# Attention and feed-forward block on eight cores: the order of small steps around the dense products

**Profile.** One profiled execution on the slowest core, in us unless ns is written; L12 is line 12 of the kernel. 1 busy time (PEld: TensorE's weight loads), 2 busy tenths in 40 slices (PEclk: granted clock), 3 DMA queues, 4 the chain that ended last, 5 costly groups with the idle time before them and its releaser, 6 DMA issues.

```text
span 103.1 us, 1783 instructions; the slowest of 8 cores (101.1 to 103.1 us)
## 1 busy us (share of the span) xinstructions
PE 88.3 (86%) x664; PEld 61.1 (59%) x664; DVE 64.9 (63%) x143; ACT 68.2 (66%) x93; POOL 17.3 (17%) x28
## 2 busy tenths in 40 slices
PE   4968989999999999999892999899999969996430
PEld 3736857858888888878661764456565636552110
DVE  2485258998768995442506777847869693545520
ACT  5004198799987657566409758999999969990000
POOL 4036073900399800000000000000000000000000
PEclk9999999999999999999999589999999999999955
DMA  2799994000000315000000055003150544001000
GB/s 78 161 233 301 327 347 190 0 6 0 3 0 0 126 78 203 3 0 0 0 0 0 6 203 202 2 6 145 59 203 16 192 161 147 6 20 40 25 21 14
DMA packets 3692, 9.09 MB, mean 88 GB/s; under 512 B 352, under 2 KB 1248, under 8 KB 3424
## 3 DMA queue, kind: packets, MB, share of 16 engines
q1 hardware_dynamic: 3680, 8.94, 25.6%
HBM read 4.22 MB, written 0.52 MB: 46 GB/s over the span
## 4 chain that ended last, share of the span: by engine, by line
PE 60%; DVE 12%; DMA 11%; ACT 6%; issue 6%; SPq 1%; DVEq 0%
PE bank L604 26%; PE bank L680 10%; DMA small<-in_small 6%; PE bank L617 5%; PE bank L662 5%; DMA mid_hi<-rows 5%; PE bank L648 4%; PE bank L585 3%; PE bank L696 3%; DVE hf L263 3%; ACT probs L512 2%; DVE up_lo L271 2%; PE bank L687 2%; DVE o_tok L356 1%; ACT probs L476 1%
## 5 line engine op out<-in xcount | busy, mean ns | idle before, releaser
L512 ACT ACTIVATE probs<-bank,shift 128x1024 f32<-128x1024 f32 x32 | 33.0, 1120 | 3.3 <-PE bank L662 3.0
L680 PE MATMUL bank<-probs,v_aug 128*32 128x256 f32 x256 | 16.9, 384 | 0.4
L494 ACT ACTIVATE bank<-bank,small 128x512 f32<-128x512 f32 x16 | 10.4, 652 | 10.3 <-PE bank L604 10.3
L604 PE MATMUL bank<-up_hi,w_hi 128*128 128x512 f32 x32 | 12.8, 401 | 0.2 <-DVE up_lo L271 0.2
L604 PE MATMUL bank<-mid_hi,w_hi 128*128 128x512 f32 x32 | 12.8, 401 | 0.0
L604 PE MATMUL bank<-up_lo,w_hi 128*128 128x512 f32 x32 | 12.6, 395 | 0.0
L604 PE MATMUL bank<-mid_lo,w_hi 128*128 128x512 f32 x32 | 12.6, 395 | 0.0
L283 DVE TENSOR_TENSOR up_lo<-bank,up_hi 128x512 fp32r<-128x512 f32 x8 | 5.5, 692 | 10.3 <-ACT up_hi L503 10.2
L680 PEld LDWEIGHTS bank<-probs,v_aug 128*32 128x32 f32 x256 | 7.1, 109 | 5.3 <-issue 1.1
L552 PE MATMUL bank<-mid_lo 128*128 128x512 f32 x20 | 7.0, 510 | 1.5 <-DVE mid_lo L224 1.5
L604 PEld LDWEIGHTS bank<-up_hi,w_hi 128*128 128x128 f32 x32 | 6.0, 188 | 2.2 <-DVE up_lo L271 0.6
(11 more groups left out here) (81 smaller groups left out, 144.7 us busy)
## 6 DMA issues: line engine op xcount, KB each, us to landing
raw<-in_weights SPq DMA_DIRECT2D x2, 1024.0 KB, 11.9
mid_hi<-rows SPq DMA_DIRECT2D x4, 512.0 KB, 3.1
xn_hi<-rows SPq DMA_DIRECT2D x2, 512.0 KB, 2.9
xn_lo<-rows SPq DMA_DIRECT2D x2, 512.0 KB, 2.9
rows<-in_x SPq DMA_DIRECT2D x2, 256.0 KB, 3.1
raw<-in_weights SPq DMA_DIRECT2D x1, 512.0 KB, 6.9
y_sum<-in_xT SPq DMA_DIRECT2D x1, 512.0 KB, 11.2
out_T<-y_sum SPq DMA_DIRECT2D x3, 128.0 KB, 2.8
```

The costliest lines, as they stand in the source:

```text
L494: nc.scalar.activation(hidden_bank(n), hidden_bank(n), ACT.Gelu, scale=scales[:, (2 + layer) * KB + b:(2 + layer) * KB + b + 1]).then_inc( ...
L512: nc.scalar.activation(probs[:, n % E_RING, half].rearrange("p g m -> p (g m)"), score_slot(2 * n + half).rearrange("p g n -> p (g n)"), A ...
L604: last = nc.tensor.matmul(hidden_bank(n), w_hi[:, at + i * HID:at + i * HID + P], h[:, u, i], start=(i == 0 and part == 0), stop=(i == KB ...
L680: last = nc.tensor.matmul(out, v_aug[:, s % 2, h, c, g], probs[:, n % E_RING, g // 2, g % 2, c * POS:(c + 1) * POS], start=(c == 0), stop= ...
```

**Starting point.**

- time, median of 3 executions: 106.55 us (lowest 106.24)
- the profiled execution: 104.88 us
- its span on the slowest core (core 2): 103.1 us
- spans of the 8 cores: 101.1 to 103.1 us
- granted TensorE clock, mean of core 2: 0.957
- TensorE busy / ScalarE busy / VectorE busy / GpSimd busy: 88.3 / 68.2 / 64.9 / 17.3 us
- chain that ended last, by engine: PE 60%, DVE 12%, DMA 11%, ACT 6%, issue 6%

**Reference program.**

```python
xn = layernorm(x)                                  # x: 32 x 256 x 128
q = xn @ wq.T + bq                                 # keys and values are the same q
scores = einsum('hbqd,hbkd->hbqk', qh, qh) / sqrt(128)   # 16 heads of width 8
attn = softmax(scores) @ qh, then @ wu.T + bu
h = silu(xn @ w1.T * s1) * (xn @ w2.T * s2)        # 128 -> 512, ternary weights
h = gelu(h @ h1.T * t1)                            # 512 -> 512
h = gelu(h @ h2.T * t2)                            # 512 -> 512
x + attn + h @ w3.T * s3                           # 512 -> 128
```

**Modification.** Six things are reordered; no arithmetic is removed. ScalarE makes the rounded copy of a hidden activation right after its own GELU, where before it made it after the next unit's. The two whole copies of the normalised input leave the front of ScalarE's list, and `q_product` moves from the gate products to behind `hidden` 1 and 2. The remainders of gate units 0 and 1 go from VectorE to GpSimd. Peak, shift, values and their copies move one to two hidden units earlier. The judging of weight sections 2 and 3 and the raising of the flag move from attention to hidden units 8 to 14. `down(1)` now waits for the flag.

```diff
 # GpSimd
             round_gate_weights()
             round_weights(1)
+            gated_low(0)
+            gated_low(1)
             round_weights(2)
-            pool.wait_ge(sem["gated_low_done"], UNITS)
             q_low(0)
...
 # VectorE
             normalise(1)
-            xn_low(1)
             for k in range(UNITS):
                 gate(k)
-                if 3 <= k < UNITS - 1:
-                    gated_low(k - 3)
-            add_bias_q(0)
-            gated_low(4)
-            add_bias_q(1)
-            gated_low(5)
-            gated_low(6)
-            gated_low(7)
+                if k == 0:
+                    xn_low(1)
+                if k == 4:
+                    gated_low(2)
+                if k == 5:
+                    gated_low(3)
+            for k in range(KB, UNITS):
+                gated_low(k)
             for n in range(2 * UNITS):
+                if n == 1:
+                    add_bias_q(0)
                 if n == 2:
+                    add_bias_q(1)
+                if n == 3:
                     judge_weights(0)
...
+                if n == 8:
+                    judge_weights(3)
+                if n == 9:
+                    largest_norms()
                 if n == 10:
-                    largest_norms()
+                    judge_weights(2)
+                    worst_low_bits()
+                if n == 11:
+                    peak_score()
                 if n == 13:
-                    peak_score()
-                if n == 15:
                     shift()
                     values_out(0)
+                if n == 14:
+                    raise_flag()
                     values_out(1)
                 hidden_low(n)
             turn(2)
             add_feed_forward(0)
             turn(3)
             add_feed_forward(1)
-            judge_weights(2)
             for s in range(SUBS):
...
-                if s == FLAG_SUB - 1:
-                    judge_weights(3)
-                    worst_low_bits()
-                if s == FLAG_SUB:
-                    raise_flag()
                 add_attention(s)
...
 # ScalarE
             xn_high(0)
             round_silu_weights()
-            xn_high(1)
-            xn_whole(0)
             for k in range(UNITS):
                 silu(k)
                 if k == 0:
-                    xn_whole(1)
-                if 3 <= k < UNITS - 1:
-                    gated_high(k - 3)
+                    xn_high(1)
+                if 2 <= k < 2 + KB:
+                    gated_high(k - 2)
             act.wait_ge(sem["tables_loaded"], 1)
             load_table(ACT.Gelu)
-            for k in range(4, UNITS):
+            for k in range(KB, UNITS):
                 gated_high(k)
+            xn_whole(0)
             for n in range(2 * UNITS):
                 gelu(n)
-                if n >= 1:
-                    hidden_high(n - 1)
-                if n < TILES:
-                    q_high(n)
-                if n == TILES:
+                if n < 2 * UNITS - 1:
+                    hidden_high(n)
+                if n == 0:
+                    xn_whole(1)
+                if n == 2:
+                    q_high(0)
+                if n == 3:
+                    q_high(1)
+                if n == 5:
                     round_pick()
...
 # TensorE
             def down(u):
                 if u == 0:
                     pe.wait_ge(sem["w_rounded"], 2 * KB + 1)
                     pe.wait_ge(sem["shift_ready"], 1)
+                else:
+                    pe.wait_ge(sem["flag_ready"], 1)
                 pe.wait_ge(sem["v_out"], u + 1)
...
             for k in range(UNITS):
                 up(k)
-                if k == 1:
+                if k == 0:
                     flip_inputs(1)
-                if k == 2:
-                    q_product(0)
-                if k == 4:
-                    q_product(1)
             for n in range(2 * UNITS - 1):
                 hidden(n)
+                if n == 1:
+                    q_product(0)
+                if n == 2:
+                    q_product(1)
+                if n == 10:
+                    flip_largest()
                 if n == 12:
-                    flip_largest()
-                if n == 14:
                     spread_peak()
                     values(0)
+                if n == 13:
+                    flip_worst()
                     values(1)
```

More of the change, by code:

```diff
@@ L71 @@
 RING = 4
-FLAG_SUB = 4
 STORES = (0, 2), (2, 4), (4, 6), (6, 7), (7, 8)
@@ L124, in project_area @@
         return sub_bank(s)[:, 2 * P:3 * P]
-    worst_area = sub_bank(FLAG_SUB)[:, 3 * P:4 * P]
     with nc.Block() as block:
@@ L208, in q_low, with gated_low @@
                                         ALU.subtract).then_inc(sem["q_low_done"], 1)
+            def gated_low(k):
+                pool.wait_ge(sem["gated_high_done"], k + 1)
+                high, low = up_hi[:, k // KB, k % KB], up_lo[:, k // KB, k % KB]
+                nc.gpsimd.tensor_tensor(low, hf[:, k], high.bitcast(F32), ALU.subtract).then_inc(sem["gated_low_pool"], 1)
             round_gate_weights()
             round_weights(1)
+            gated_low(0)
+            gated_low(1)
             round_weights(2)
-            pool.wait_ge(sem["gated_low_done"], UNITS)
             q_low(0)
@@ L268, in gated_low @@
                 dve.wait_ge(sem["gated_high_done"], k + 1)
-                dve.wait_ge(sem["gated"], k + 1)
                 high, low = up_hi[:, k // KB, k % KB], up_lo[:, k // KB, k % KB]
@@ L317, in raise_flag @@
                 dve.wait_ge(sem["worst_flipped"], 1)
+                dve.wait_ge(sem["v_done"], 2)
                 dve.wait_ge(sem["peak_done"], 1)
-                nc.vector.tensor_reduce(out=mem["peak"][:, 1:2], in_=worst_area[0:1], axis=AX.X, op=ALU.max).then_inc(sem["flag_steps"], 1)
+                nc.vector.tensor_reduce(out=mem["peak"][:, 1:2], in_=flip_area(1)[0:1], axis=AX.X, op=ALU.max).then_inc(sem["flag_steps"], 1)
                 nc.vector.tensor_scalar(parts[:, 0:1], mem["peak"][:, 0:1], LARGEST_EXPONENT / SCORE_SCALE, None, ALU.is_le).then_inc(sem["flag_steps"], 1)
@@ L347, in values_out @@
                     dve.wait_ge(sem["o_flipped"], s - 1)
-                if s == FLAG_SUB + 2:
-                    dve.wait_ge(sem["worst_flipped"], 1)
                 nc.vector.tensor_copy(v_aug[:, s % 2].rearrange("p h c g v -> p (h c g) v")[:, :, 0:HD],
@@ L601, in hidden @@
                     if b == 0:
-                        pe.wait_ge(sem["low_done" if layer else "gated_low_done"], u * KB + i + 1)
+                        if layer == 1:
+                            pe.wait_ge(sem["low_done"], u * KB + i + 1)
+                        elif u == 0 and i < 2:
+                            pe.wait_ge(sem["gated_low_pool"], i + 1)
+                        else:
+                            pe.wait_ge(sem["gated_low_done"], u * KB + i - 1)
                     for part, h in enumerate((high, low)):
@@ L633, in flip_worst @@
                 pe.wait_ge(sem["worst_ready"], 1)
-                nc.tensor.transpose(worst_area[0:1], mem["largest"][:, 1:2], mem["ident"]).then_inc(sem["worst_flipped"], 1)
+                pe.wait_ge(sem["q_added"], 2)
+                nc.tensor.transpose(flip_area(1)[0:1], mem["largest"][:, 1:2], mem["ident"]).then_inc(sem["worst_flipped"], 1)
             def values(s):
@@ L693, in project @@
                     pe.wait_ge(sem["v_out"], s + 3)
-                if s == FLAG_SUB:
-                    pe.wait_ge(sem["flag_ready"], 1)
                 nc.tensor.matmul(project_area(s), mem["wu"], o_feat[:, 0, (s % 2) * P:(s % 2 + 1) * P], start=True, stop=True).then_inc(sem["projected"], 1)
@@ L738, in _ @@
                     values(s)
-                    if s == FLAG_SUB + 2:
-                        flip_worst()
                     flip_outputs(s - 2)
@@ L973 @@
         "q_product q_added q_high_done q_low_done turned moved0 moved1 moved2 moved3 ones_set squared largest_done largest_flipped peak_done peak_spread shift_ready "
-        "weights_judged up_done silu_done gated gated_high_done gated_low_done hidden_done gelu_done high_done last_high_done low_done down_done ff_added "
+        "weights_judged up_done silu_done gated gated_high_done gated_low_done gated_low_pool hidden_done gelu_done high_done last_high_done low_done down_done ff_added "
         "v_done v_out scores_done exp_done pv_done o_turned o_inverted o_normed o_flipped o_copied projected attention_added "
```

**After the run.** The edit saved 4.5% of the run time.

The changed kernel takes 101.31 us (median of 10 executions, 100.84 to 101.63) against 106.36 us for the kernel before, timed on the same chips. The ratio is 0.9547, 95% interval 0.9508 to 0.9586, so 4.5% faster, about 4.8 us. Executions in which one die (cores 0 to 3 or 4 to 7) ran slower than the other as a whole are left out of the ratios and of the per-core numbers here.

What follows compares the result with a forecast made beforehand. Attention was taken to run at ScalarE's pace, 1.03 us per exponent, so earlier gains are kept to the end. Gains of 0.3 + 0.3 + 0.6 + 1.83 + 0.37 = 3.4 us led to 103.2 us, between 101.8 and 105.0 us.

Steps and rivals of the forecast that it cites:

- the main mechanism: Passage to attention: unit 14's rounded copy, behind the last GELU, held table, shift and value copies; TensorE idled 2.02 us.
- 0.3 + 0.3 + 0.6 + 1.83 + 0.37 = 3.4 us: Forecast gains: second hidden layer's earlier start, TensorE's peak wait, earlier exponents, and two ScalarE pauses closing.
- ScalarE's pause of 1.83 us: Attention's start: this pause and one of 0.37 us close, as the last product no longer waits or runs slowly.
- The front of the kernel: Gate products to second hidden layer: last SiLU ends near 19.1, not 22.2 us, but only 0.3 us is kept.
- TensorE's wait for the peak: Passage to attention: with the peak a unit or two earlier, a 0.3 us wait on TensorE goes.
- The first two terms: Second hidden layer starting 0.3 us earlier, and TensorE's 0.3 us wait for the peak going.
- The earlier table for the exponents: Passage to attention: exponents start 0.6 us sooner relative to the last GELU.
- The judging in attention: Attention: judging hardly on the path, so moving it brings about nothing; VectorE has some 1.1 us free per hidden unit.
- The other side: Queries' product: TensorE's wait ahead grows, its clock falls after, costing 2 to 3 us more; time ends at 107.0 us.

**Why the prediction was wrong.**

It called the direction, the place and the main mechanism, and erred in the size and in smaller steps: 103.2 us (101.8 to 105.0) against a measured 101.31 us.

**Main cause of the gain.** ScalarE rounded each activation only after the next unit's GELU. The copy of hidden unit 14 so waited for the last GELU, and behind its remainder on VectorE stood the softmax shift and the value copies that free TensorE's last product of tile 0. VectorE before, core 2:

```profile
55.08 0.69 DVE L283 TENSOR_TENSOR up_lo<-bank,up_hi 128x512 fp32r<-128x512 f32 x1 [3.48 <-ACT up_hi L503]
55.69 0.15 DVE L312 TENSOR_SCALAR shift<-bank 128x1 f32<-128x1 f32 x1
55.75 0.48 DVE L350 COPY v_aug<-bank 128x128 f32<-128x128 f32 x2
```

TensorE idled 2.02 us, and in the profiled execution its clock fell to half in that passage on 6 of 8 cores. With the copy's order alone changed the kernel took 101.65 us, ratio 0.956, against 0.9547 for the whole change. The earlier shift and value copies close the idle by themselves too, but with the rest of the change and late copies the kernel took 103.56 us, ratio 0.9716.

**The step that failed: the sum was taken from one execution and subtracted from the median of others.** The forecast added up gains read from one core whose mean clock was 0.957 (0.3 + 0.3 + 0.6 + 1.83 + 0.37 = 3.4 us) and took them off 106.55 us. But that execution took 104.88 us, not 106.55. The gap of 1.7 us between the two stood in the table of the kernel before, and the sum took no account of it. Each timed execution of the kernel before has a core at a clock of 0.931 to 0.950, and the change removes what makes it slow: after it no core was under 0.968. A core that kept its clock (0.968 or more) gained 2.2 us (101.1 to 98.9), the slowest core 4.3 us (103.8 to 99.5). The other 2.1 us is put down to the clock. Two runs show that the clock has a cost of its own: eight useless products in the idle made the kernel before 1.7% faster and left its full-clock cores as they were, and putting 1.77 us of idle back into the kernel after cost 1.1 us on full-clock cores and 2.1 us on the slowest. A trace with only the front of the kernel changed shows the spans rising with the falls of the clock: 100.7 and 101.5 us on the two cores without one, 102.7 and 102.8 us with one behind the idle, 103.5 to 104.3 us on the four with a second one in the hidden unit ahead of it.

The same sum taken off 104.88 us would have given 101.5 us, close to 101.31 us. That would have been luck in part: on the profiled core the change brought 2.7 us and not 3.4 us, and the profiled execution of the kernel after took 102.28 us.

**ScalarE's pause of 1.83 us** ahead of its third exponent was taken as one amount for all cores and executions. It was mostly clock: in the same execution the eight cores paused 0.30 to 1.83 us there, and the cores whose products behind the idle kept full clock 0.30 or 0.31 us. The Trainium skill describes in "TensorE: Matmul & The Clock Gate", HAM oscillation, a kernel whose long waits for DMA between bursts of products each throttle TensorE again. This trace shows it behind a shorter idle and not every time: after the same 2.02 us, products are 0.43 us apart on one core and 0.23 us on another. In What's actually happening the page says that the number of slow products at the start of a kernel differs from run to run; here, in mid-kernel, it differed from core to core of one execution.

**The front of the kernel** was forecast to give its early start back but for 0.3 us. Right in kind: hidden units start 2.2 us earlier, the queries' product then waits 0.73 us and takes its time in the hidden layers. The rest of 0.3 us did not come: the second hidden layer starts 0.12 us later. With the front of the kernel alone changed the time was 106.19 against 106.13 us.

**TensorE's wait for the peak** (the largest score, 0.3 us) went, yet the last GELU began when it did, 53.85 against 53.87 us. With the 0.12 us lost ahead of it, that is 0.14 us gained. The first two terms together brought 0.02 us of the 0.6 us.

**The earlier table for the exponents** (0.6 us) was nearly right: the time from the start of the last GELU to the first exponent fell by 0.52 us.

**The judging in attention** was said to bring about nothing. Core 2, from which the sum was read, had a pause of 0.80 us there from a late DMA. On 6 of 8 cores ScalarE paused 0.73 us there instead. With the judging put back into attention, VectorE held TensorE 0.72 us, and ScalarE had this pause on all 8 cores. The kernel then took 101.53 us, ratio 0.9643 (0.9529 to 0.9758), and this interval holds both no cost and a cost of the whole pause.

**The other side**, a longer wait ahead of the queries' product and a fallen clock behind it (107.0 us), did not occur: the wait was 0.73 us, and all cores kept 0.968 or more.

**What to carry to other kernels.**

When a program runs on several cores, read the clock and span of every core before summing. Here an idle of TensorE cost about twice as much on the slowest core as on one that kept its clock (2.1 against 1.1 us), and one profiled core shows one draw of it. Take a forecast gain off the time of the execution that it was read from, and if the timed executions are slower than that one, ask whether the change removes the reason. And where an engine's list runs a step one unit late, look at the end of the loop: the last step waits for the last unit, and with it all that stands behind it on the next engine.

**What the runs showed of the hardware that was not expected.**

- The same idle in the same place brings half clock on one core and not on another: the products behind it ran slowly on 5 of 8 cores in the profiled execution of before (2.02 us of idle), and on 4 of 8 with 1.77 us of idle put back into the kernel after.
- The clock can fall ahead of the long idle. With the front alone changed, hidden unit 15 on 4 of 8 cores ran at 0.43 us a product; on core 0 this was from 52.35 us on, ahead of the 1.93 us idle that ends at 58.00 us. In the kernel before 1 of 8 cores did so, and 1 of 8 with useless products in the idle. It came after a 0.32 us wait and a row of small products, which the kernel with the copy's order alone changed keeps without that loss (there without the 0.32 us wait). What tips it stays open.
- A transfer of 512 KB that takes 3.1 us in the median took 5.05 us on core 2, before and after alike, and 5.07 us on core 6 before, and paused ScalarE there for 0.8 us; why is open.
